# A language-model layer's attention: weighing four score tiles at a time, with three single PSUM banks for score tiles and three for maximum pieces

### What does this kernel compute?

```python
# S = 2048 tokens, D = 1024, 32 heads of 32, slopes: one ALiBi slope per head
def reference(x, ...):
    h = tok(x, ...)                      # embedding rows plus three LoRA terms
    h = h + attn(layernorm(h), w_attn, b_attn, w_proj, b_proj)
    return h + ffn(layernorm(h), ...)    # base matmul, router, LoRA experts

def attn(hidden_states, w_attn, b_attn, w_proj, b_proj):
    qkv = hidden_states @ w_attn + b_attn
    q, k, v = jnp.split(qkv, 3, axis=-1)          # each reshaped to B, S, 32, 32
    scores = jnp.einsum('bqhd,bkhd->bhqk', q, k) * (1 / 32)
    rel = pos[None, :] - pos[:, None]
    scores = jnp.where(rel <= 0, scores + slopes[:, None, None] * rel, -jnp.inf)
    attn = softmax(scores, axis=-1)
    out = jnp.einsum('bhqk,bkhd->bqhd', attn, v).reshape(B, S, 1024)
    return out @ w_proj + b_proj
```

### Which lines change?

Weighing batches become four slots instead of two, and run at least eight slots behind instead of four. The maximum pieces become 512 keys wide instead of 1024, 40 for each head instead of 24; they are placed one at each step, the last four all at step 36. `p_s` and `p_t` become three single banks each (before: two of two banks, and two of one), used in rotation by running numbers. The partial maxima of a row are up to four instead of two, so both halves of the rows now take a reduction of their own ahead of the split of the maxima.

```diff
@@ -30,7 +30,7 @@
 QG = 4
 NG = NT // QG
 ATT_SCALE = 1.0 / HD
-CHUNK = 1024
+CHUNK = 512
 MASKED = -1.0e36
 
 E = 8
@@ -533,11 +533,13 @@
 
 
 
-    LAG = 4
-    BATCH = 2
+    LAG = 8
+    BATCH = 4
     PIECE = 256
     RAW = 20
     HALVES = 2
+    BUFS = 3
+    AT = tuple(min(36, i) for i in range(40))
 
     def __init__(self):
         self.groups = list(range(NG - 1, -1, -1))
@@ -552,8 +554,7 @@
         self.ahead.append(("turn", 1))
 
         scores = [x for x in self.ahead if x[0] == "score"]
-        cost = [min(CHUNK, self.width(x) - x[3]) // P for x in scores]
-        timed = [(sum(cost[:i]) * (n - 4) // sum(cost), x) for i, x in enumerate(scores)]
+        timed = list(zip(self.AT, scores, strict=True))
         self.last_piece = [max(t for t, x in timed if x[1] // 2 == b) for b in range(self.HALVES)]
         timed += [(self.last_piece[b] + 3 + 0.1, ("turn", b)) for b in range(self.HALVES)]
         for u in range(NG):
@@ -599,12 +600,6 @@
             taken += x[0] != "turn"
         return out
 
-    def buffer(self, h, i):
-
-        late = sum(1 for _, x in self.items if x[0] == "output" and x[2])
-        if isinstance(h, int) and h <= 0:
-            return (i + (len(self.ahead) if h == 0 else 0)) % 2
-        return (len(self.ahead) - late + i) % 2
 
 
 def back(h, s, by, n):
@@ -625,7 +620,7 @@
     plan = HeadPlan()
     N = len(plan.slots)
     NI = len(plan.items)
-    assert NI % 2 == 0 and N % plan.RAW == 0 and N % 2 == 0 and NG % 2 == 0 and len(plan.ahead) % 2 == 0
+    assert N % plan.RAW == 0 and N % 2 == 0 and NG % 2 == 0
     BF16 = mybir.dt.bfloat16
     ROWS = 3 * HD
     KR = ROWS + 4
@@ -642,8 +637,8 @@
         qs = [sb(f"qs{b}", [P, T], F32R) for b in range(3)]
         ks = [sb(f"ks{b}", [P, T], F32R) for b in range(3)]
         vs = [sb(f"vs{b}", [P, NT, VC]) for b in range(3)]
-        top = sb("top", [P, NT, 2])
-        peak = sb("peak1", [P, HQ])
+        top = sb("top", [P, NT, T // CHUNK])
+        peak = sb("peak1", [P, 2, HQ])
         w_hl = sb("w_hl", [P, 2, 2, HQ], F32R)
         turned = [sb(f"turned{b}", [2 * HQ, P]) for b in range(2)]
         pt = [sb(f"pt{k}", [P, HALF]) for k in range(plan.RAW)]
@@ -651,8 +646,8 @@
         ot = [sb(f"ot{k}", [OR, HALF]) for k in range(2)]
         share = sb("share", [P, QG])
         osum = sb("osum", [P, QG, VC])
-        p_s = [ps(f"p_s{k}", [P, CHUNK]) for k in range(2)]
-        p_t = [ps(f"p_t{k}", [P, HALF]) for k in range(2)]
+        p_s = [ps(f"p_s{k}", [P, CHUNK]) for k in range(plan.BUFS)]
+        p_t = [ps(f"p_t{k}", [P, HALF]) for k in range(plan.BUFS)]
         p_o = [ps(f"p_o{k}", [P, HALF]) for k in range(2)]
 
         tables_made = sem("tables_made")
@@ -780,23 +775,22 @@
 
             def peaks(half):
 
-                return peak[:] if half == 0 else top[:, 0:HQ, 0]
+                return peak[:, half, :]
 
             def peak_of(h, half, d):
 
                 dve.wait_ge(item_used, d + 1)
-                if half == 0:
-                    dve.tensor_reduce(peak[:], top[:, HQ:NT, :], AX_X, ALU.max).then_inc(w_step, 1)
+                low = (1 - half) * HQ
+                dve.tensor_reduce(peak[:, half, :], top[:, low:low + HQ, 0:(low + HQ) * P // CHUNK], AX_X, ALU.max).then_inc(w_step, 1)
 
             def w_high(h, half):
 
-                if half == 0:
-                    dve.wait_ge(w_step, 3 * h + 1)
+                dve.wait_ge(w_step, 4 * h + 2 * half + 1)
                 dve.tensor_scalar(w_hl[:, half, 0, :], peaks(half), -1.0, None, ALU.mult).then_inc(w_step, 1)
 
             def w_low(h, half):
 
-                dve.wait_ge(w_step, 3 * h + 2 + half)
+                dve.wait_ge(w_step, 4 * h + 2 * half + 2)
                 dve.scalar_tensor_tensor(out=w_hl[:, half, 1, :], in0=peaks(half), scalar=-1.0, in1=wide(w_hl[:, half, 0, :]),
                                          op0=ALU.mult, op1=ALU.subtract).then_inc(w_made, 1)
 
@@ -806,7 +800,7 @@
 
             first = plan.period(-1)
             for _, x, n, d in first:
-                item(-1, x, n, d, n % 2)
+                item(-1, x, n, d, n % plan.BUFS)
                 for half in range(2):
                     if x[0] == "score" and d == last_piece(first, half):
                         peak_of(0, half, d)
@@ -819,7 +813,7 @@
                 for s in range(N):
                     for i, (t, x, n, d) in enumerate(items):
                         if t == s:
-                            item(h, x, n, d, plan.buffer(h, i))
+                            item(h, x, n, d, n % plan.BUFS)
                     for half in range(2):
                         if more and plan.last_piece[half] + 1 == s:
                             w_high(h + 1, half)
@@ -835,7 +829,7 @@
             heads(dve, period)
             for i, (x, n, d) in enumerate(tail(plan)):
                 dve.wait_ge(o_made, NG * (H - 1) + x[1])
-                output(x, n, d, plan.buffer(H - 1, len(plan.present(H - 1)) + i))
+                output(x, n, d, n % plan.BUFS)
                 share_of(H - 1, x, d)
                 share_out(H - 1, x, d)
 
@@ -848,7 +842,7 @@
                 if exists(before[0]):
                     after(act, pv_done, N * before[0] + before[1] + 1)
                 act.wait_ge(st_done, N * h + s + 1)
-                act.activation(pt[s % plan.RAW][:, c:], p_t[s % 2][:, c:], ACT.Exp).then_inc(exp_done, 1)
+                act.activation(pt[s % plan.RAW][:, c:], p_t[(N * h + s) % plan.BUFS][:, c:], ACT.Exp).then_inc(exp_done, 1)
 
             def copy_out(h, u):
                 if not exists(h):
@@ -870,7 +864,7 @@
             act.wait_ge(tables_made, 1)
             for _, x, n, _ in plan.period(-1):
                 if x[0] == "turn":
-                    take_rows(0, 0, x, n, n % 2)
+                    take_rows(0, 0, x, n, n % plan.BUFS)
 
             def period(h, b):
                 items = plan.period(h)
@@ -878,7 +872,7 @@
                     exponentials(h, b, s)
                     for i, (t, x, n, _) in enumerate(items):
                         if t == s and x[0] == "turn":
-                            take_rows(h + 1, (b + 1) % 3, x, n, plan.buffer(h, i))
+                            take_rows(h + 1, (b + 1) % 3, x, n, n % plan.BUFS)
                     for u in range(NG):
                         at = plan.ends[u] + plan.LAG
                         if at % N == s:
@@ -927,10 +921,10 @@
                     pe.wait_ge(item_used, d + 1)
 
             def item(h, b, i, x, n, buf):
-                if i >= 2:
-                    free(plan.period(h)[i - 2][1], plan.period(h)[i - 2][3], h)
+                if i >= plan.BUFS:
+                    free(plan.period(h)[i - plan.BUFS][1], plan.period(h)[i - plan.BUFS][3], h)
                 elif exists(h):
-                    free(plan.period(h - 1)[i - 2][1], plan.period(h - 1)[i - 2][3], h - 1)
+                    free(plan.period(h - 1)[i - plan.BUFS][1], plan.period(h - 1)[i - plan.BUFS][3], h - 1)
                 if x[0] == "score":
                     last = score(h + 1, (b + 1) % 3, x, buf)
                 elif x[0] == "turn":
@@ -945,13 +939,13 @@
                 c = masked_columns(g, k)
                 if k == 0 and u % 2 == 0:
                     pe.wait_ge(rows_in[b][u // 2], (h - b) * 32 + 96)
-                before = back(h, s, 2, N)
+                before = back(h, s, plan.BUFS, N)
                 if exists(before[0]):
                     after(pe, exp_done, N * before[0] + before[1] + 1)
-                last = pe.matmul(p_t[s % 2][:, c:], ks[b][0:KR, k * P:(k + 1) * P],
+                last = pe.matmul(p_t[(N * h + s) % plan.BUFS][:, c:], ks[b][0:KR, k * P:(k + 1) * P],
                                  qs[b][0:KR, g * HALF + c:(g + 1) * HALF], start=True, stop=(k < QG * g))
                 if k >= QG * g:
-                    last = pe.matmul(p_t[s % 2][:, c:c + P], ident_b[:], mask_b[:], start=False, stop=True)
+                    last = pe.matmul(p_t[(N * h + s) % plan.BUFS][:, c:c + P], ident_b[:], mask_b[:], start=False, stop=True)
                 last.then_inc(st_done, 1)
 
             def weigh(h, b, at):
@@ -983,7 +977,7 @@
 
             pe.wait_ge(key_rows_in, 48)
             for i, (_, x, n, _) in enumerate(plan.period(-1)):
-                item(-1, 2, i, x, n, n % 2)
+                item(-1, 2, i, x, n, n % plan.BUFS)
 
             def period(h, b):
                 items = plan.period(h)
@@ -994,14 +988,14 @@
                         weigh(hh, b if hh == h else (b + 2) % 3, at)
                     for i, (t, x, n, _) in enumerate(items):
                         if t == s:
-                            item(h, b, i, x, n, plan.buffer(h, i))
+                            item(h, b, i, x, n, n % plan.BUFS)
             heads(pe, period)
             for s in range(N - plan.LAG, N, plan.BATCH):
                 weigh(H - 1, (H - 1) % 3, s)
             for i, (x, n, d) in enumerate(tail(plan)):
```

(4 more changed lines are left out.)

### Where does the old version spend its time?

The page is one execution under the profiler, slowest core; times in us unless marked ns, Lnnn a source line. Parts: engine busy times, 40 slices in busy tenths (PEclk is TensorE's granted clock), DMA queues, the critical chain, the costliest instruction groups (busy, mean ns, idle before and its releaser), DMA issues. The chain is left out here.

```text
span 2596.2 us, 36902 instructions
## 1 busy us (share of the span) xinstructions
PE 2483.6 (96%) x13888; PEld 1658.5 (64%) x13888; DVE 1286.6 (50%) x2176; ACT 990.7 (38%) x1888; POOL 175.7 (7%) x180
## 2 busy tenths in 40 slices
PE   6789999999699999999999999999999989989999
PEld 5678888888455555555555555555555548867887
DVE  6832222222256565656565656565656523445444
ACT  2211111111045555555656565656565641011000
POOL 5300000000000000000000000000000013221111
PEclk9999999999789999999999999999999989988999
DMA  5543333332412121212121212121212021121001
GB/s 171 162 135 105 95 101 97 106 99 80 97 36 53 36 53 37 52 38 52 38 52 39 51 39 51 39 50 39 50 40 49 2 94 45 47 80 54 32 32 41
DMA packets 70129, 166.78 MB, mean 64 GB/s; under 512 B 10461, under 2 KB 27869, under 8 KB 63709
## 3 DMA queue, kind: packets, MB, share of 16 engines
q1 hardware_dynamic: 62952, 140.82, 20.7%
q0 software_dynamic: 7040, 24.12, 3.3%
HBM read 105.11 MB, written 59.28 MB: 63 GB/s over the span
## 5 line engine op out<-in xcount | busy, mean ns | idle before, releaser
L754 DVE TENSOR_REDUCE top<-p_s 128x1 f32<-128x1024 f32 (+7 forms) x768 | 694.7, 913 | 543.0 <-PE p_s L907 294.0
L851 ACT ACTIVATE pt<-p_t 128x512 f32<-128x512 f32 (+3 forms) x1280 | 655.4, 532 | 543.6 <-PE p_t L954 285.0
L979 PE MATMUL p_o<-pt,vs 128*33 128x256 f32 (+1 forms) x4608 | 619.9, 374 | 0.0
L951 PE MATMUL p_t<-qs,ks 100*128 100x512 f32 (+3 forms) x1280 | 537.3, 433 | 1.5 <-ACT pt L851 1.0
L904 PE MATMUL p_s<-ks,qs 100*128 100x512 f32 (+3 forms) x1280 | 421.0, 401 | 26.7 <-DMA qs<-rows_scratch 20.8
L979 PEld LDWEIGHTS p_o<-pt,vs 128*33 128x33 f32 x4608 | 229.1, 110 | 203.6 <-issue 83.8
L951 PEld LDWEIGHTS p_t<-qs,ks 100*128 100x128 f32 x1280 | 246.2, 193 | 174.3 <-ACT pt L851 101.1
L904 PEld LDWEIGHTS p_s<-ks,qs 100*128 100x128 f32 x1280 | 228.4, 195 | 133.0 <-DVE top L754 60.7
L99 PE MATMUL p_y<-xh,wq_h 128*128 128x512 f32 x768 | 302.5, 394 | 9.8 <-DVE wq_l L484 9.8
L101 PE MATMUL p_y<-xh,wq_l 128*128 128x512 f32 x768 | 299.9, 390 | 0.0
L100 PE MATMUL p_y<-xl,wq_h 128*128 128x512 f32 x768 | 299.4, 390 | 0.0
(11 more groups left out here) (153 smaller groups left out, 2361.7 us busy)
## 6 DMA issues: line engine op xcount, KB each, us to landing
qs<-qh_scratch SPq DMA_DIRECT2D x64, 256.0 KB
ks<-kh_scratch SPq DMA_DIRECT2D x64, 256.0 KB
wq_raw<-in_w_qkv POOLq DMA_DIRECT2D x24, 512.0 KB, 4.5
v_scratch<-v_out SPq DMA_DIRECT2D x32, 264.0 KB, 2.5
vs<-v_scratch SPq DMA_DIRECT2D x32, 264.0 KB
h_scratch<-w_row SPq DMA_DIRECT2D x16, 512.0 KB, 4.5
qh_scratch<-y_h SPq DMA_DIRECT2D x32, 256.0 KB, 2.6
ql_scratch<-y_l SPq DMA_DIRECT2D x32, 256.0 KB, 3.3
```

Source lines behind the costliest of these rows:

```text
L754: dve.tensor_reduce(top[:, t, c // CHUNK:c // CHUNK + 1], p_s[buf][:, 0:width], AX_X, ALU.max).then_inc(item_used, 1)
L851: act.activation(pt[s % plan.RAW][:, c:], p_t[s % 2][:, c:], ACT.Exp).then_inc(exp_done, 1)
L951: last = pe.matmul(p_t[s % 2][:, c:], ks[b][0:KR, k * P:(k + 1) * P], qs[b][0:KR, g * HALF + c:(g + 1) * HALF], start=True, stop=(k < QG * g))
L979: last = pe.matmul(p_o[u % 2][to:to + VC, lo:hi], vs[b][:, k, :], pt[s % plan.RAW][:, lo:hi], start=first, stop=(k >= QG * g + QG - 2 and ...
```

### How long did it take before?

| | before |
|---|---|
| median of 3 runs | 2595.0 us (2594.62 to 2599.84) |
| profiled execution | 2597.84 us, span 2596.2 us |
| TensorE matmul busy | 2483.6 us, 96% of the span |
| VectorE busy | 1286.6 us, 50% |
| ScalarE busy | 990.7 us, 38% |
| `p_o` weighing, L979 | 4608 records, 619.9 us busy |
| `p_t` score tiles, L951 | 1280 records, 537.3 us busy |
| `p_s` pieces, L904 | 1280 records, 421.0 us busy |
| maximum reduction, L754 | 768 records, 694.7 us busy |
| exponential, L851 | 1280 records, 655.4 us busy |

### What was predicted before the run?

TensorE was taken to bound attention: four slots fall from 4.22 to 1.85 + 2.06 = 3.91 us, 0.31 less; ten cycles in each of 32 heads give about 99 us off 2595, so 2496 us, 8 times in 10 between 2465 and 2545.

### What happened to the run time?

New time over old: 0.9716, so faster.

The changed kernel takes 2523.88 us (median of 3 runs, 2519.95 to 2524.76) against 2595.0 us: a ratio of 0.9716, with a 95% interval of 0.9693 to 0.974. The profiled execution took 2519.95 us with a span of 2518.3 us.

A forecast was written before the change was run, and what follows sets the result against it.

The forecast's parts named there:

- a turn between weighing and score matmuls: TensorE's attention stage: switching between the two matmul kinds costs time; halving the switches saves 0.31 us per four slots.
- 1.85 us for a batch of sixteen records: Weighing matmuls on TensorE: one batch of four slots takes 0.99 + 2 x 0.43 = 1.85 us.
- 3.91 us for four slots: TensorE's attention cycle: batch 1.85 us plus eight score matmuls 2.06 us, against 4.22 us before.
- new waits would be few: TensorE in attention: four reductions or exponentials fit into 3.91 us, so few new waits were expected; no size given.
- old waits gone and new ones come would nearly cancel: Attention stage: the third buffer should also remove some old waits, so the sum was left uncut; no size given.
- The strongest way to the other side: Score run at VectorE's pace, no overlap with the batch: 4.62 us for four slots, 2723 us; slower given 0.07.
- three banks let both run on under the batch: Score buffers in PSUM: with three banks, VectorE's reductions and ScalarE's exponentials continue during the weighing batch; no size given.
- 0.13 of its own: Weighing on TensorE: each batch carries about 0.13 us of its own, from four records at 0.56 and eight at 0.99.
- 0.09 on the record before it: Score matmul just before a weighing batch: 0.32 us against 0.235 among its kind, some 0.09 more.
- 0.09 on the record behind it: Score matmul just after a weighing batch: 0.33 us against 0.235 among its kind, some 0.09 more.
- the masks "stay as they are": Mask matmuls in the attention stage: claimed to stay unchanged, as column counts and transposes do; no time counted.

### Why was the prediction right, and where a term was too large?

In this part a batch is a group of weighing matmuls (finished score tiles times values), a p_t is a score tile that ScalarE takes the exponential of, a p_s is a piece that VectorE reduces to a maximum, and a run is the score matmuls between two batches.

**The main cause.** The gain is the halved number of weighing batches, and it is there only because three score tiles in PSUM let the longer runs pass. With the batch put back to two slots alone, the kernel took 2592 us, against 2524 changed and 2597 for the kernel before on the same chip. With batches of four and the old two score tiles and pieces it took 2714 us; with all of the change but the third score tile, 2635 us. Neither half of the change is worth more than 5 us by itself; together they are worth 71.

**What was right.** The forecast was 2496 us (2465 to 2545), faster, by pricing a turn between weighing and score matmuls in the start-to-start distances of the timeline: 1.85 us for a batch of sixteen records and 3.91 us for four slots. Measured in a stretch of the changed kernel were 1.85 and 3.97, the latter with one mask inside. The view that new waits would be few also held: in the changed kernel TensorE has no idle time that ends with ScalarE's exponentials in the stretch from 1050 to 1850 us, and this is its only row of waits there (us in total, times, longest):

```profile
PE p_s L898 <- DVE top L749: 4.4, 19, 0.2
```

That old waits gone and new ones come would nearly cancel (0.40 against 0.68 us in a head) was argued without sizes, and is in part luck. The strongest way to the other side, a run paced by VectorE with buffers that run out, at 2723 us, did not come. The 2714 us of batches of four with the old banks show that running out of buffers can cost that much, there mostly in waits for ScalarE's exponentials (60.2 us of TensorE's idle time in 800) and little for VectorE's reductions (7.0). The forecast said that three banks let both run on under the batch, and did not price what two would cost. The runs showed that the third score bank is the condition for the whole gain.

**The term that was too large.** The sum was 99 us, 71 came. In the profiled executions the attention stage, which the sum is for, fell by 71.5 us and the whole program by 77.9; 5.3 of the difference are the maxima of head 0, computed ahead of the stage, which the sum did not count. The forecast gave each batch taken away 0.31 us: 0.13 of its own, 0.09 on the record before it and 0.09 on the record behind it, and held that the masks "stay as they are". Ten batches fewer in each head gave:

| in one head, us | forecast | measured |
|---|---|---|
| the batches' own time (18.00 to 16.77) | -1.3 | -1.23 |
| records just before a batch, 20 to 10 | -0.9 | -1.02 (6 x 0.09 and 4 masks x 0.12) |
| score matmuls first behind another kind | -0.9 (10 fewer) | -0.27 (45 to 42, 3 x 0.09) |
| old waits before transposes of outputs | not counted | -0.40 |
| new waits: step 36, transposes of the maxima | not counted | +0.42 + 0.26 |
| sum | -3.1 | -2.24 |
| a head, start to start (43.23 to 40.88) | | -2.35 |

The third row is the term that was mis-sized. A score matmul of 512 columns takes 0.23 us behind one of its kind, 0.34 behind a batch, and also 0.32 behind a mask's matmul. The timeline of the changed kernel on diagonal tiles shows it:

```profile
1532.91 0.48 PE L945 MATMUL p_t<-qs,ks 100*128 100x512 f32 x1
1533.23 0.23 PE L948 MATMUL p_t<-mask_b,ident_b 128*128 128x128 bf16 x1
1533.27 0.47 PE L898 MATMUL p_s<-ks,qs 100*128 100x512 f32 x1
1533.59 0.34 PE L945 MATMUL p_t<-qs,ks 100*128 100x384 f32 x1
1533.77 0.23 PE L948 MATMUL p_t<-mask_b,ident_b 128*128 128x128 bf16 x1
1533.81 0.36 PE L898 MATMUL p_s<-ks,qs 100*128 100x256 f32 x1
```

The p_s at 1533.27 takes 0.32 us to the next start, with no batch near it. The mask itself costs 0.04 (1533.23 to 1533.27); what it costs is on the record behind it. A head has 32 masks. Before, 12 of them stood before a batch or a transpose, which would have cost the same start behind them anyway; after, 5 do, and the other 27 each break a run of score matmuls. So of ten starts that the batches gave back, seven went to masks: 7 x 0.09 x 32 = 20 us of the missing 28. This is read off the traces by count. The trial of it, both kernels without masks, did not confirm it in time: there the change gained 62 us and not more than 71. Its traces point the same way, though: all ten starts came back (25 to 15 in a head), and with waits left out the records outside the batches fell by about 0.4 us a head more than with masks, some 14 us in all (an estimate from start-to-start distances sorted by kind, width and neighbours). The waits hid it: they grew by 1.0 to 1.4 us a head without masks, against 0.2 to 0.5 with them.

The rest of the missing part is waits. At step 36, where four pieces stand together and three buffers hold them, the fourth waits:

```profile
1537.50 0.36 PE L898 MATMUL p_s<-ks,qs 100*128 100x256 f32 x1
1537.71 0.23 PE L901 MATMUL p_s<-ident_b,mask_b 128*128 128x128 bf16 x1
1538.17 0.33 PE L898 MATMUL p_s<-ks,qs 100*128 100x128 f32 x1 [0.23 <-DVE top L749]
```

From mask to piece it takes 0.46 us instead of 0.04. New waits less old ones are 0.28 us in a head, or 9 us. They could not be had back by spreading the pieces evenly and sending the transposes of the maxima one step later: that took 2554 us, 30 more, a head 42.00 us instead of 40.88, most of it in new waits beside the transposes (0.42 us from a mask to a transpose of outputs that waited for ScalarE's copy, against 0.07). The waits cannot be priced one by one as the table does; how much of the gain hangs on the one-a-step placing stays open.

**Why two buffers did not pass.** A run of score matmuls makes a p_t every 0.46 us (one p_t and one p_s at 0.23), and an exponential of 512 columns takes 0.599 us. With two p_t, the third tile of the run waits for the first's exponential. With only that bank put back a head grew by 3.62 us. In seven of its ten runs the third tile came about 0.2 us late. In the other three ScalarE had two finished outputs to copy first (1.21 us), and the tile came about 0.65 us late, in one place 0.89 us from p_s to p_t with a wait of 0.50 (estimates by the same sorting: 1.4 and 1.9 us in a head). So the larger part is not the exponential's own length but the copies in front of it. With three p_t the exponentials run on under the next batch: in the stretch shown of the changed kernel the last of a run ends at 1523.19, within the batch from 1522.41 to 1523.82. The Trainium skill, Perfetto Trace Analysis, section Optimization Strategy, says that consistent bubbles on the engine that should be saturated can mean that there isn't enough SBUF or PSUM for the next tile. The traces agree: taking that one bank away brought 25.7 us of p_t's idle time in 800 us and cost 111 us in all.

### What carries over to other kernels?

Where one engine alternates between two kinds of matmul, price a turn by start-to-start distances, on both sides of it, and then count the starts that will stand first behind another kind in the new order: small matmuls of a third kind (masks, transposes) break a run as a large batch does. Longer runs of one kind need enough buffers for the whole burst, and for whatever else the consumer has to do ahead of it; at equal mean load two instead of three turned a gain of 71 us into a loss of 37. Change batch and buffers together, and test each alone before giving the gain to either.

### What did the runs show of the hardware that was not expected?

A mask's matmul in bf16 of 128 columns takes 0.04 us to the next start but adds 0.09 to the 512-column matmul behind it (0.32 against 0.23), more than twice its own time. Without the 32 masks a head went from 43.23 to 40.23 us, 0.094 for each mask and what hangs on it; the whole kernel went from 2597 us, on the same chip, to 2500.

The weight load of a score matmul lasts 0.19 us in the records and is hidden where score matmuls alternate between p_t and p_s with different weights: they start every 0.23 us. The Trainium skill, TensorE: Matmul & The Clock Gate, section Back-to-back issue gap, says that the spacing in a stream of weight loads and matmuls is set by both, pipelined through the queue, and gives some 216 ns for an isolated matmul of 512 columns at the full clock. The 0.23 us here, at a granted clock of 1.00, is near the isolated figure; that the 0.19 us load adds little agrees with the pipelining. The 131 ns that the Trainium skill gives in the same section for such a stream with 512 columns are not met here; the measured 0.23 us decides.
